# Last choice of slots: ScalarE makes all normalised rows, GpSimd the two products of the tables, tiles in four shares

## The chip, the cores and the metric

One core of one Trainium2 chip runs the kernel. The metric is the device time of one execution in microseconds; the kernel before has a median of 1891.32 us over three runs.

## The reference

The input x has 128 sequences of 64 rows with 128 features, 8192 rows in all. Each of two decoder layers adds three things to x, each computed from the layer-normalised x: self-attention, cross-attention with a context, and a layer of experts. The part that matters here is the last of the six, where each row goes to the one expert of eight with the highest score:

```python
def _L1_ffn_ref(x, wr, br, w1, b1, w2, b2):
    scores = jnp.einsum('bsh,he->bse', x, wr) + br
    expert_id = jnp.argmax(scores, axis=-1)
    h = jnp.einsum('bsh,ehf->ebsf', x, w1) + b1[:, None, None, :]
    h = jax.nn.gelu(h, approximate=False)
    y = jnp.einsum('ebsf,efh->ebsh', h, w2) + b2[:, None, None, :]
    one_hot = jax.nn.one_hot(expert_id, E, dtype=x.dtype)
    out = jnp.einsum('ebsh,bse->bsh', y, one_hot)
    return out
...
x = x + _L1_ffn_ref(_layernorm(x, axis=-1), L1_ffn_wr, L1_ffn_br, L1_ffn_w1, L1_ffn_b1, L1_ffn_w2, L1_ffn_b2)
```

The kernel does not compute all experts for all rows. It sorts the rows by expert into slots and gathers them.

## The kernel before, in words

The 8192 rows are 64 tiles of 128 rows (`NT = 64`), four tiles to a group (`GROUP = 4`). The program is a series of stages, each a `Block` with code for the five engines and a barrier of all engines at its end. Inside a stage the order on each engine is the order in which the code is written, and semaphores tie the engines together.

The function `chosen_slots` (L941 to L1177) is the stage before each expert layer and is used twice: with `top = 2` for the first layer (two experts a row, 16 tiles of slots) and with `top = 1` for the last layer (one expert a row, `NS = 71` tiles of slots). The tiles and tensors of both uses appear in the trace under the same names with the use's number left out (`c_xn`, `c_row_hot`). The last use is the one that the change is about. What its engines do there:

- SyncE loads two constant tables of bf16 into all partitions: `index` (2 MB, L1034) and `tile_number` (1.1 MB, L1037). Then it stores the normalised rows to HBM, one group at a time and by turns a group of ScalarE (L1042) and a group of GpSimd (L1044), and at the end waits until all stores have landed (L1045 to L1047).
- ScalarE and GpSimd make the normalised rows, 32 tiles each, one instruction a tile (L1057 and L1028), into a ring of three buffers of a group for each engine (`RING = 3`). A buffer is written again when its store has landed.
- VectorE finds each row's expert, ranks the rows inside the experts with the help of two matmuls (L1068, L1069), and so has each row's slot, split into a tile number and a place (`part`, L1142). Then, in two halves of 32 tiles, it makes two one-hots: `row_hot` (L1146), 128 places by 32 tiles, and `tile_hot` (L1148), 32 tiles by 71. From `tile_hot` it makes the two products `listed`, one with the tile's number (L1152) and one with the row's place (L1153), and signals `listed_ready` (L1154). Each of these instructions waits for the one before it (`op`). After the second half it compares the expert limits for `tile_expert` (L1163 to L1166).
- TensorE waits for `listed_ready` and then adds up, tile by tile, `row_hot` times `listed`: the table of which row stands in which slot, 64 matmuls of 142 columns, 32 behind each signal (L1074).
- VectorE copies that table and turns it into `gather_idx` and `scatter_idx` (L1169 to L1176). Then comes the barrier.

The next stage is `one_expert_ffn`. GpSimd issues 71 gathers, each of 128 rows of x with its normalised copy (L2255), TensorE multiplies them by the weights, ScalarE applies the gelu, and GpSimd scatters the results to the output (L2261).

Of the kernel before, what the change touches and what calls it, by code (L numbers as in the profile page):

```python
# [18 lines left out]
ALU = mybir.AluOpType  # L19
# [3 lines left out]
P = 128  # L23
# [12 lines left out]
GROUP = 4  # L36
# [54 lines left out]
def bc(ap, axis, n):  # L91

    return ap.unsqueeze(axis).to_broadcast([*ap.shape[:axis], n, *ap.shape[axis:]])
# [17 lines left out]
def group(g):  # L111

    return bass.ds(g * GROUP, GROUP)
# [828 lines left out]
def chosen_slots(nc, k, name, top, slots, xn_dram=None):  # L942
# [11 lines left out]
    NT = k.tiles  # L954
    NS = slots
    with ExitStack() as c:
# [5 lines left out]
        def sem(n):  # L962
            return new_sem(f"{name}_{n}")
# [18 lines left out]
        part = sb("part", [P, 2, top, NT], BF16)  # L982
        zeros = sb("zeros", [P, NE])
# [33 lines left out]
        @block.gpsimd  # L1017
        def _(pool):
            pool.memset(goes_on[:], 1.0).then_inc(goes_on_ready, 1)
            pool.wait_ge(goes_on_ready, 1)  # L1020
            pool.memset(goes_on[:, :, 0:1], 0.0).then_inc(goes_on_ready, 1)
            if xn is not None:
                for g in range(half_groups):
                    if g >= RING:
                        pool.wait_ge(pool_stored[g % RING], 16 * (g // RING))
                    for n in range(GROUP):
                        t = g * GROUP + n
                        op = pool.tensor_scalar(xn[:, 0, g % RING, n], k.x_res[:, t], k.ln_scale[:, t:t + 1],  # L1028
                                                k.ln_shift[:, t:t + 1], ALU.mult, ALU.add)
                    op.then_inc(pool_rows, 1)  # L1030

        @block.sync
        def _(sp):
            sp.dma_start(index[:].rearrange("p a t -> p (a t)"), k.in_index.to_broadcast([P, P * NT]))\  # L1034
                .then_inc(index_loaded, 16)
            if tile_number is not None:
                sp.dma_start(tile_number[:].rearrange("p t s -> p (t s)"), k.in_tile_number.to_broadcast([P, NT * NS]))\  # L1037
                    .then_inc(index_loaded, 16)
            if xn is not None:
                for g in range(half_groups):  # L1040
                    sp.wait_ge(act_rows, g + 1)
                    sp.dma_start(xn_dram[group(half_groups + g)].rearrange("n p c -> p n c"), xn[:, 1, g % RING])                        .then_inc(act_stored[g % RING], 16)  # L1042
                    sp.wait_ge(pool_rows, g + 1)
                    sp.dma_start(xn_dram[group(g)].rearrange("n p c -> p n c"), xn[:, 0, g % RING])                        .then_inc(pool_stored[g % RING], 16)  # L1044
                for n in range(RING):  # L1045
                    sp.wait_ge(act_stored[n], 16 * len(range(n, half_groups, RING)))
                    sp.wait_ge(pool_stored[n], 16 * len(range(n, half_groups, RING)))  # L1047

        @block.scalar
        def _(act):  # L1050
            if xn is not None:
                for g in range(half_groups):
                    if g >= RING:
                        act.wait_ge(act_stored[g % RING], 16 * (g // RING))
                    for n in range(GROUP):
                        t = (half_groups + g) * GROUP + n
                        op = act.activation(xn[:, 1, g % RING, n], k.x_res[:, t], ACT.Identity,  # L1057
                                            scale=k.ln_scale[:, t:t + 1], bias=k.ln_shift[:, t:t + 1])
                    op.then_inc(act_rows, 1)
            if top == 2:  # L1060
                act.wait_ge(d_ready, 1)
                act.activation(w[:, 1], w[:, 0], ACT.Exp).then_inc(e_ready, 1)

        @block.tensor
        def _(pe):
            flat = sel_bf[:].rearrange("p n e -> p (n e)")
            pe.wait_ge(sel_ready, 1)
            pe.matmul(ps_r[:, 0:NT * NE], k.before[:], flat, start=True, stop=True)  # L1068
            pe.matmul(ps_n[:, 0:NT * NE], k.ones_bf[:], flat, start=True, stop=True).then_inc(ranks_made, 1)  # L1069
            for n in range(top):  # L1070
                for half in range(2):
                    pe.wait_ge(listed_ready, 2 * n + half + 1)
                    for t in range(HALVES[half].start, HALVES[half].stop):
                        mm = pe.matmul(ps_l[:, 0:lists * NS], row_hot[n][:, :, t],  # L1074
                                       listed[n][:, t].rearrange("p l s -> p (l s)"),
                                       start=(n == 0 and t == 0), stop=(n == top - 1 and t == NT - 1))
            mm.then_inc(listed_made, 1)

        @block.vector
        def _(dve):  # L1080
# [63 lines left out]
            for n in range(top):  # L1144
                for half, of in enumerate(HALVES):
                    op(dve.tensor_tensor(row_hot[n][:, :, of], index[:, :, of], bc(part[:, 1, n, of], 1, P), ALU.is_equal))  # L1146
                    shape = [P, NT // 2, NS]
                    op(dve.tensor_tensor(tile_hot[:, of], bc(k.iota_s[:, 0:NS], 1, NT // 2),  # L1148
                                         part[:, 0, n, of].unsqueeze(2).to_broadcast(shape), ALU.is_equal))
                    number = (k.iota_s1[:, n * NT + of.start:n * NT + of.stop].unsqueeze(2).to_broadcast(shape) if top == 2 else  # L1150
                              tile_number[:, of])
                    op(dve.tensor_tensor(listed[n][:, of, 0], tile_hot[:, of], number, ALU.mult))  # L1152
                    op(dve.tensor_scalar(listed[n][:, of, 1], tile_hot[:, of], k.place[:], None, ALU.mult))  # L1153
                    dve.memset(zeros[:, 0:1], 0.0).then_inc(listed_ready, 1)  # L1154

            if top == 2:
                dve.wait_ge(e_ready, 1)
# [1483 lines left out]
```

## Time and profile before

| what | us |
|---|---|
| median of three runs (1889.29 to 1893.16) | 1891.32 |
| the profiled execution | 1892.67 |
| its span | 1890.8 |
| span from the last stage's barrier release to the next one's first gather | 1614.9 to 1652.7 |
| in 1614.9 to 1651.7: VectorE busy | 29.46 |
| in 1614.9 to 1651.7: GpSimd busy | 28.11 |
| in 1614.9 to 1651.7: ScalarE busy | 12.64 |
| in 1614.9 to 1651.7: TensorE busy | 8.71 |

Times in rows are microseconds from the start of the span unless they are marked as ns. PE is TensorE, PEld its weight loads, DVE VectorE, ACT ScalarE, POOL GpSimd, SPq SyncE's queue. A row of a timeline gives the start, the time, the engine, the line, the operation, output and inputs with their shapes, the number of instructions, and in brackets the idle time ahead with what ended it. An instruction of GpSimd or VectorE that has begun but is held back counts as busy, so a long instruction may be one that waits.

### The profile page before, as it was taken

The numbers are of one execution on the slowest core, as the hardware profiler recorded it, in microseconds if no ns is written. First come the engines' busy times: TensorE is split into PE (matmuls) and PEld (weight loads), VectorE is DVE, ScalarE is ACT, GpSimd is POOL, SyncE is SP. The second block draws the span as 40 slices with busy tenths as digits, with TensorE's granted clock in tenths as the row PEclk, the third lists the DMA queues.
The fourth block names the chain that finished last, engine by engine and source line by source line (L and its number), as shares of the span: only waits on it lengthen the run. The fifth ranks groups of instructions, "written<-read, shape, count | busy, mean of one in ns | idle before, by whom it ended". The sixth has DMA issues, their size and how long they took to land. (4 is left out here: it accounts for less than half of the span.)

```text
span 1890.8 us, 63683 instructions
## 1 busy us (share of the span) xinstructions
PE 1624.9 (86%) x24719; PEld 1369.9 (72%) x24719; DVE 1426.0 (75%) x3215; ACT 952.6 (50%) x2012; POOL 1406.3 (74%) x1253
## 2 busy tenths in 40 slices
PE   4999999999988364899999999999998689177776
PEld 2788888777778353777787888888887579167776
DVE  6888888888875824888999888888886756755554
ACT  3687878777763313444444434444443521244443
POOL 3778788888884554989999988888887258666654
PEclk9999999999998676999999999999999789588888
DMA  8000050000000413444443434434342265421211
GB/s 256 9 10 8 6 191 13 19 18 17 17 9 1 134 34 99 123 113 119 121 109 94 99 96 97 97 96 98 97 97 64 74 197 173 164 71 59 63 56 39
DMA packets 155072, 154.03 MB, mean 81 GB/s; under 512 B 37246, under 2 KB 106944, under 8 KB 154160
## 3 DMA queue, kind: packets, MB, share of 16 engines
q1 hardware_dynamic: 140528, 130.91, 25.5%
q0 software_dynamic: 6704, 15.61, 2.8%
q10 hardware_dynamic: 7696, 5.71, 1.1%
q8 instruction: 76, 1.25, 0.3%
q14 instruction: 68, 0.56, 0.1%
HBM read 58.77 MB, written 26.71 MB: 45 GB/s over the span
## 5 line engine op out<-in xcount | busy, mean ns | idle before, releaser
L1454 POOL TENSOR_TENSOR wa_rot<-wa_rot,wa_cross 128x1024 f32<-128x1024 f32 x128 | 304.7, 2381 | 52.9 <-DVE wa_cross L1666 52.5
L413 POOL TENSOR_TENSOR sa_sd<-sa_sd,sa_mx 128x1024 f32<-128x1024 f32 x128 | 245.0, 1914 | 87.3 <-DVE sa_mx L662 86.2
L1663 DVE TENSOR_TENSOR wa_rot<-wa_ps_qk,cos 128x1024 f32<-128x1024 f32 x128 | 155.7, 1217 | 42.4 <-PE wa_ps_qk L1520 42.4
L1619 ACT COPY wa_pt<-wa_ps_svt 128x1024 f32<-128x1024 f32 x64 | 64.9, 1014 | 228.5 <-PE wa_ps_svt L1556 228.5
L662 DVE TENSOR_REDUCE sa_mx<-sa_sd 128x16 f32<-128x1024 f32 x128 | 154.8, 1209 | 0.0
L1460 POOL TENSOR_TENSOR wa_sd<-wa_sd,wa_mx 128x1024 f32<-128x1024 f32 x64 | 121.8, 1903 | 37.3 <-DVE wa_mx L1679 37.3
L1520 PE MATMUL wa_ps_qk<-wa_xt,l_wk 128*128 128x128 f32 x1024 | 135.9, 288 | 12.1 <-DVE wa_cross L1666 12.0
L542 PEld LDWEIGHTS sa_ps_o<-sa_vbd,sa_pt 128*64 128x64 f32 x4096 | 136.6, 139 | 11.6 <-issue 8.1
L542 PE MATMUL sa_ps_o<-sa_vbd,sa_pt 128*64 128x18 f32 x4096 | 140.8, 211 | 1.8 <-DVE sa_o L691 1.8
L531 PE MATMUL sa_ps_st<-ident,sa_sd 128*128 128x128 f32 x1024 | 136.5, 277 | 4.5 <-DVE sa_sd L657 1.5
L1520 PE MATMUL wa_ps_qk<-wa_xt,l_wq 128*128 128x128 f32 x1024 | 134.2, 285 | 6.5 <-DVE wa_cross L1666 4.1
L609 ACT COPY sa_pt<-sa_ps_st 128x1024 f32<-128x1024 f32 x128 | 129.6, 1012 | 18.2 <-PE sa_ps_st L531 14.0
L420 POOL TENSOR_TENSOR sa_km<-sa_k,head_mask 128x512 f32<-128x512 f32 x128 | 133.0, 1039 | 5.3 <-ACT sa_k L591 5.0
L603 ACT ACTIVATE sa_sd<-sa_sd 128x1024 f32<-128x1024 f32 x128 | 136.4, 1066 | 0.0
L1520 PEld LDWEIGHTS wa_ps_qk<-wa_xt,l_wk 128*128 128x128 f32 x1024 | 123.5, 197 | 17.7 <-DVE wa_cross L1666 14.2
L1520 PEld LDWEIGHTS wa_ps_qk<-wa_xt,l_wq 128*128 128x128 f32 x1024 | 122.1, 195 | 13.7 <-issue 9.8
L1580 PE MATMUL wa_ps_o<-l_wo,wa_ot 128*128 128x128 f32 x1024 | 127.1, 278 | 5.1 <-ACT wa_ot L1625 5.1
L1465 POOL TENSOR_TENSOR wa_sd<-wa_sd,wa_rec 128x1024 f32<-128x1024 f32 x64 | 121.8, 1903 | 5.0 <-DVE wa_rec L1689 5.0
L1580 PEld LDWEIGHTS wa_ps_o<-l_wo,wa_ot 128*128 128x128 f32 x1024 | 121.1, 194 | 6.1 <-ACT wa_ot L1625 6.1
L1530 PE MATMUL wa_ps_svt<-l_wv,wa_xt 128*64 128x512 f32 x512 | 124.1, 605 | 0.0
L2261 POOL DMA_INDIRECT out_dram<-m_y,scatter_idx x71 | 71.6, 1008 | 70.2 <-DVE m_xb L2345 37.9
L2295 PE MATMUL m_y<-m_wt,m_hid 128*128 128x128 f32 x568 | 91.2, 311 | 36.3 <-issue 26.0
(313 smaller groups left out, 4311.1 us busy)
## 6 DMA issues: line engine op xcount, KB each, us to landing
wa_whole<-wa_rot SPq DMA_DIRECT2D x1024, 64.0 KB, 2.0
choice_dram<-sa_zero_rows SPq DMA_DIRECT2D x32, 256.0 KB, 3.4
choice<-choice_dram SPq DMA_DIRECT2D x32, 256.0 KB, 3.6
x_res<-in_x_dram SPq DMA_DIRECT2D x16, 256.0 KB, 6.9
sa_ctx_t<-in_ctx_t_dram SPq DMA_DIRECT2D x64, 64.0 KB, 1.8
c_index<-in_index_dram SPq DMA_DIRECT2D x2, 2048.0 KB, 7.9
xn_dram<-c_xn SPq DMA_DIRECT2D x16, 256.0 KB, 3.1
cs_ctx_t<-in_ctx_t_dram SPq DMA_DIRECT2D x16, 256.0 KB, 2.9
```

The costliest lines, as they stand in the source:

```text
L413: pool.tensor_tensor(sd[:, v % 4], sd[:, v % 4], mx[:, v % 4].unsqueeze(2).to_broadcast([P, H0, SEQ]), ALU.subtract).then_inc(sub_ready, 1)
L420: pool.tensor_tensor(km[:, v % 2], bc(k_sb[:, v % 2], 1, GRP), k.head_mask[:].to_broadcast([P, GRP, P]), ALU.mult).then_inc(km_ready, 1)
L531: mm = pe.transpose(pt_ps[:, m], flat[:, m], k.ident[:])
L542: mm = pe.matmul(o_ps[rows, 2 * m:2 * m + 2], pt[:, v % 2, m, rows], vbd[:, v, b, m], start=True, stop=True)
L603: act.activation(sd[:, v % 4], sd[:, v % 4], ACT.Exp, scale=scale).then_inc(p_ready, 1)
L609: act.copy(pt[:, v % 2], pt_ps).then_inc(pt_ready, 1)
L662: dve.tensor_reduce(mx[:, v % 4], sd[:, v % 4], AX.X, ALU.max).then_inc(mx_ready, 1)
L1454: pool.tensor_tensor(rot[n][:, v % 2], rot[n][:, v % 2], cross[n][:], ALU.add)\
L1520: mm = pe.matmul(ps_qk[:, half, j * P:(j + 1) * P], weight[:, half, j], xt[:, v], start=True, stop=True)
L1530: mm = pe.matmul(ps_svt[half * SEQ:(half + 1) * SEQ, b], xt[:, v, b * SEQ:(b + 1) * SEQ], k.l1_wv[:, half], start=True, stop=True)
L1580: mm = pe.matmul(ps_o[:, 0, 0], ot[:, v % 2, m], k.l1_wo[:, m], start=(m == 0), stop=(m == PAIRS - 1))
L1663: dve.tensor_tensor(rot[n][:, v % 2].rearrange("p f j t -> p (f j) t"), src.rearrange("p f j t -> p (f j) t"), bc(k.cos[:], 1, 2 * QUADS), ...
```

## The change

In the last use (`top == 1`) GpSimd makes no normalised rows; ScalarE makes all 64 tiles, and SyncE stores its 16 groups in one series. GpSimd makes the two products `listed` instead of VectorE. The 64 tiles go in four shares of 16 instead of two halves; VectorE makes for each share `tile_hot`, then `row_hot`, with a semaphore of its own each (`hot_ready`, `rows_ready`) and without waiting for itself in between. TensorE waits four times, for `listed_ready` and `rows_ready`. In the first use (`top == 2`) the halves and the rows stay as they are; only the first of the two products is no longer waited for by the second.

```diff
-        HALVES = [slice(0, NT // 2), slice(NT // 2, NT)]
+        SHARES = 2 if top == 2 else 4
+        TILES = [slice(n * NT // SHARES, (n + 1) * NT // SHARES) for n in range(SHARES)]
...
-        half_groups = NT // GROUP // 2
+        pool_groups = NT // GROUP // 2 if top == 2 else 0
+        act_groups = NT // GROUP - pool_groups
+        hot_ready, rows_ready = sem("hot_ready"), sem("rows_ready")
...
+            if top == 1:
+                pool.wait_ge(index_loaded, 32)
+                for share, of in enumerate(TILES):
+                    pool.wait_ge(hot_ready, share + 1)
+                    pool.tensor_tensor(listed[0][:, of, 0], tile_hot[:, of], tile_number[:, of], ALU.mult)
+                    pool.tensor_scalar(listed[0][:, of, 1], tile_hot[:, of], k.place[:], None, ALU.mult)\
+                        .then_inc(listed_ready, 1)
             if xn is not None:
-                for g in range(half_groups):
+                for g in range(pool_groups):
...
-                for g in range(half_groups):
+                for g in range(act_groups):
                     sp.wait_ge(act_rows, g + 1)
...
+                    sp.dma_start(xn_dram[group(pool_groups + g)].rearrange("n p c -> p n c"), xn[:, 1, g % RING])\
+                        .then_inc(act_stored[g % RING], 16)
+                    if g < pool_groups:
+                        sp.wait_ge(pool_rows, g + 1)
...
-                for half in range(2):
-                    pe.wait_ge(listed_ready, 2 * n + half + 1)
-                    for t in range(HALVES[half].start, HALVES[half].stop):
+                for share in range(SHARES):
+                    pe.wait_ge(listed_ready, SHARES * n + share + 1)
+                    if top == 1:
+                        pe.wait_ge(rows_ready, share + 1)
+                    for t in range(TILES[share].start, TILES[share].stop):
...
+                for of in TILES:
+                    shape = [P, NT // SHARES, NS]
+                    dve.tensor_tensor(tile_hot[:, of], bc(k.iota_s[:, 0:NS], 1, NT // SHARES),
+                                      part[:, 0, 0, of].unsqueeze(2).to_broadcast(shape), ALU.is_equal).then_inc(hot_ready, 1)
+                    dve.tensor_tensor(row_hot[0][:, :, of], index[:, :, of], bc(part[:, 1, 0, of], 1, P), ALU.is_equal)\
+                        .then_inc(rows_ready, 1)
```

On VectorE, in the last use, from the cast of `part` to the copy of the table, the rows before were:

```order
L1142 CAST c_part<-c_part_i 128x128
L1146 TENSOR_TENSOR c_row_hot<-c_index,c_part 128x128x32
L1148 TENSOR_TENSOR c_tile_hot<-iota_s,c_part 128x2272
L1152 TENSOR_TENSOR c_listed<-c_tile_hot,c_tile_number 128x32x71
L1153 TENSOR_SCALAR c_listed<-c_tile_hot,place 128x32x71
L1154 MEMSET c_zeros 128x1
...
L1163 TENSOR_TENSOR c_ge<-iota_s,c_small 128x568
L1165 TENSOR_REDUCE c_ids<-c_ge 128x71
L1166 TENSOR_SCALAR tile_expert<-c_ids 128x71
L1169 COPY c_table<-c_l 128x142
```

and with the change, on the same engine at the same place:

```order
L1158 CAST c_part<-c_part_i 128x128
L1179 TENSOR_TENSOR c_tile_hot<-iota_s,c_part 128x1136
L1181 TENSOR_TENSOR c_row_hot<-c_index,c_part 128x128x16
...
L1191 TENSOR_TENSOR c_ge<-iota_s,c_small 128x568
L1193 TENSOR_REDUCE c_ids<-c_ge 128x71
L1194 TENSOR_SCALAR tile_expert<-c_ids 128x71
L1197 COPY c_table<-c_l 128x142
```

The five rows from L1146 to L1154 stood there twice, the two from L1179 to L1181 stand there four times; the products have left this engine, and `tile_hot` now comes ahead of `row_hot`.

On GpSimd, in the last use, the 32 rows of L1028 (`TENSOR_SCALAR c_xn`) stood behind the two memsets. With the change there stands:

```order
L1022 MEMSET c_goes_on 128x512
L1024 MEMSET c_goes_on 128x8
L1029 TENSOR_TENSOR c_listed<-c_tile_hot,c_tile_number 128x16x71
L1030 TENSOR_SCALAR c_listed<-c_tile_hot,place 128x16x71
L1029 TENSOR_TENSOR c_listed<-c_tile_hot,c_tile_number 128x16x71
L1030 TENSOR_SCALAR c_listed<-c_tile_hot,place 128x16x71
L1029 TENSOR_TENSOR c_listed<-c_tile_hot,c_tile_number 128x16x71
L1030 TENSOR_SCALAR c_listed<-c_tile_hot,place 128x16x71
L1029 TENSOR_TENSOR c_listed<-c_tile_hot,c_tile_number 128x16x71
L1030 TENSOR_SCALAR c_listed<-c_tile_hot,place 128x16x71
```

Eight instructions of 16 tiles by 71 slots have taken the place of 32 of 128 by 128, and each pair waits for a `tile_hot` of VectorE. ScalarE's row of `c_xn` in the last use reads x64 where it read x32.

## Rows read from the trace of the kernel before

**Rows 1.** Waits of SyncE's queue, 1614 to 1652: us, times, longest
```profile
SPq L1044 <- POOL c_xn L1028: 18.4, 7, 6.6
SPq L1047 <- DMA xx_dram<-c_xn: 1.8, 1, 1.8
```
**Rows 2.** Timeline: the last store, and the next stage's first gather
```profile
1649.12 0.36 SPq L1044 DMA_DIRECT2D xx_dram<-c_xn  x1
...
1652.73 1.09 POOL L2255 DMA_INDIRECT m_xg<-xx_dram,gather_idx  x1 [3.63 <-SPq L2220]
```
**Rows 3.** Timeline of VectorE, last choice of slots
```profile
1627.95 2.29 DVE L1146 TENSOR_TENSOR c_row_hot<-c_index,c_part 128x4096 bf16<-128x4096 bf16 x1
1630.28 2.66 DVE L1148 TENSOR_TENSOR c_tile_hot<-iota_s,c_part 128x2272 bf16<-128x2272 f32 x1
1632.97 1.48 DVE L1152 TENSOR_TENSOR c_listed<-c_tile_hot,c_tile_number 128x2272 bf16<-128x2272 bf16 x1
1634.49 0.88 DVE L1153 TENSOR_SCALAR c_listed<-c_tile_hot,place 128x2272 bf16<-128x2272 bf16 x1
1635.41 2.41 DVE L1146 TENSOR_TENSOR c_row_hot<-c_index,c_part 128x4096 bf16<-128x4096 bf16 x1
...
1642.99 0.87 DVE L1163 TENSOR_TENSOR c_ge<-iota_s,c_small 128x568 f32<-128x568 f32 x1
...
1646.98 0.31 DVE L1169 COPY c_table<-c_l 128x142 f32<-128x142 f32 x1 [1.90 <-PE c_l L1074]
...
1648.38 0.37 DVE L1176 TENSOR_TENSOR scatter_idx<-c_id_i,c_ids 128x71 uint32<-128x71 int32 x1
```
**Rows 4.** Timeline of GpSimd beside it
```profile
1628.23 2.33 POOL L1028 TENSOR_SCALAR c_xn<-x_res,ln_scale,ln_shift 128x128 f32<-128x128 f32 x1 [5.70 <-DMA xx_dram<-c_xn]
1630.55 2.71 POOL L1028 TENSOR_SCALAR c_xn<-x_res,ln_scale,ln_shift 128x128 f32<-128x128 f32 x1
...
1634.75 0.94 POOL L1028 TENSOR_SCALAR c_xn<-x_res,ln_scale,ln_shift 128x128 f32<-128x128 f32 x1
```
**Rows 5.** Tile c_xn, 1614 to 1652: ns min/median/max of one; landing of its stores
```profile
L1028 POOL TENSOR_SCALAR c_xn<-x_res,ln_scale,ln_shift x32: 442/458/2714, 1615.9 to 1648.7; 128x128 f32<-128x128 f32 x32
...
DMA to landing us min/median/max: 2.1/3.2/10.8
```
**Rows 6.** Other work of GpSimd: groups (busy us, mean ns), and tile cs_cs (ns min/median/max)
```profile
L1454 POOL TENSOR_TENSOR wa_rot<-wa_rot,wa_cross 128x1024 f32<-128x1024 f32 x128 | 304.7, 2381 | 52.9 <-DVE wa_cross L1666 52.5
L1460 POOL TENSOR_TENSOR wa_sd<-wa_sd,wa_mx 128x1024 f32<-128x1024 f32 x64 | 121.8, 1903 | 37.3 <-DVE wa_mx L1679 37.3
L2042 POOL TENSOR_TENSOR cm_prod<-xt_all,cm_w_rows 128x512 f32<-128x512 f32 x14 | 17.8, 1270 | 4.5 <-DMA cm_w_rows<-w_dram 4.5
...
L1816 POOL TENSOR_SCALAR cs_cs<-xt_all,l_wcq,l_w_q x16: 767/768/966, 1481.8 to 1518.3; 128x512 f32<-128x512 f32 x16
```
**Rows 7.** Timeline of the stage before, GpSimd and VectorE side by side
```profile
1562.47 1.28 POOL L2049 TENSOR_TENSOR cm_feat<-cm_feat,xt_all 128x512 f32<-128x512 f32 x1 [0.40 <-ACT cm_feat L2131]
...
1563.52 0.77 DVE L2171 TENSOR_TENSOR cm_feat<-xt_all,cm_q2c 128x512 f32<-128x512 f32 x1
...
1563.70 1.72 POOL L2055 TENSOR_TENSOR cm_xb<-x_res,l_bl 128x512 f32<-128x512 f32 x1
```
**Rows 8.** Timeline of TensorE: the products behind the second signal
```profile
1643.13 3.75 PE L1074 MATMUL c_l<-c_listed,c_row_hot 128*128 128x142 bf16 x32 [3.65 <-DVE c_zeros L1154]
```
**Rows 9.** Timeline of ScalarE: the first rows, and those behind the first stores
```profile
1614.96 4.73 ACT L1057 ACTIVATE c_xn<-x_res,ln_shift,ln_scale 128x128 f32<-128x128 f32 x12 [15.90 <-PEq L1960]
1627.41 6.26 ACT L1057 ACTIVATE c_xn<-x_res,ln_shift,ln_scale 128x128 f32<-128x128 f32 x16 [7.73 <-DMA xx_dram<-c_xn]
```
**Rows 10.** Timeline: end of the first choice of slots, and its first gather
```profile
672.02 0.18 DVE L1176 TENSOR_TENSOR scatter_idx<-c_id_i,c_ids 128x16 uint32<-128x16 int32 x1
...
673.63 1.19 POOL L1215 DMA_INDIRECT m_xg<-xn_dram,gather_idx  x1 [19.20 <-issue]
```

More of the change, by code:

```diff
@@ L1039, in _ @@
             if xn is not None:
-                for g in range(half_groups):
+                for g in range(act_groups):
                     sp.wait_ge(act_rows, g + 1)
-                    sp.dma_start(xn_dram[group(half_groups + g)].rearrange("n p c -> p n c"), xn[:, 1, g % RING])                        .then_inc(act_stored[g % RING], 16)
-                    sp.wait_ge(pool_rows, g + 1)
-                    sp.dma_start(xn_dram[group(g)].rearrange("n p c -> p n c"), xn[:, 0, g % RING])                        .then_inc(pool_stored[g % RING], 16)
+                    sp.dma_start(xn_dram[group(pool_groups + g)].rearrange("n p c -> p n c"), xn[:, 1, g % RING])\
+                        .then_inc(act_stored[g % RING], 16)
+                    if g < pool_groups:
+                        sp.wait_ge(pool_rows, g + 1)
+                        sp.dma_start(xn_dram[group(g)].rearrange("n p c -> p n c"), xn[:, 0, g % RING])\
+                            .then_inc(pool_stored[g % RING], 16)
                 for n in range(RING):
-                    sp.wait_ge(act_stored[n], 16 * len(range(n, half_groups, RING)))
-                    sp.wait_ge(pool_stored[n], 16 * len(range(n, half_groups, RING)))
+                    sp.wait_ge(act_stored[n], 16 * len(range(n, act_groups, RING)))
+                    if pool_groups:
+                        sp.wait_ge(pool_stored[n], 16 * len(range(n, pool_groups, RING)))
         @block.scalar
@@ L1051, in _ @@
             if xn is not None:
-                for g in range(half_groups):
+                for g in range(act_groups):
                     if g >= RING:
@@ L1055, in _ @@
                     for n in range(GROUP):
-                        t = (half_groups + g) * GROUP + n
+                        t = (pool_groups + g) * GROUP + n
                         op = act.activation(xn[:, 1, g % RING, n], k.x_res[:, t], ACT.Identity,
@@ L1143, in _, with rows_of @@
             dve.wait_ge(index_loaded, 16 if top == 2 else 32)
[L1144 to L1154, printed above, removed]
+            def rows_of(n, of):
+                op(dve.tensor_tensor(row_hot[n][:, :, of], index[:, :, of], bc(part[:, 1, n, of], 1, P), ALU.is_equal))
@@ new lines, in lists_of @@
+            def lists_of(n, of, number):
+                dve.tensor_tensor(listed[n][:, of, 0], tile_hot[:, of], number, ALU.mult)
+                op(dve.tensor_scalar(listed[n][:, of, 1], tile_hot[:, of], k.place[:], None, ALU.mult))
+                dve.memset(zeros[:, 0:1], 0.0).then_inc(listed_ready, 1)
+            if top == 2:
+                shape = [P, NT // SHARES, NS]
+                for n in range(top):
+                    for of in TILES:
+                        rows_of(n, of)
+                        op(dve.tensor_tensor(tile_hot[:, of], bc(k.iota_s[:, 0:NS], 1, NT // SHARES),
+                                             part[:, 0, n, of].unsqueeze(2).to_broadcast(shape), ALU.is_equal))
+                        lists_of(n, of, k.iota_s1[:, n * NT + of.start:n * NT + of.stop].unsqueeze(2).to_broadcast(shape))
+            else:
+                for of in TILES:
+                    shape = [P, NT // SHARES, NS]
+                    dve.tensor_tensor(tile_hot[:, of], bc(k.iota_s[:, 0:NS], 1, NT // SHARES),
+                                      part[:, 0, 0, of].unsqueeze(2).to_broadcast(shape), ALU.is_equal).then_inc(hot_ready, 1)
+                    dve.tensor_tensor(row_hot[0][:, :, of], index[:, :, of], bc(part[:, 1, 0, of], 1, P), ALU.is_equal)\
+                        .then_inc(rows_ready, 1)
```

## The prediction

> **What bounds the kernel now.** The change touches the stage that chooses the slots of the last expert layer, and that stage has a barrier at each end, so the question is what arrives last at its second barrier. I read the waits of the DMA queue first. SyncE waits 18.4 us in seven pieces for GpSimd's normalised rows, and only 1.8 us, once, for a store to land after that [rows 1]. The last store is issued at 1649.12, and the next stage's first gather starts at 1652.73, which is 3.61 us later [rows 2]. The stage therefore ends with GpSimd's rows. Then I read VectorE. Its last instruction of the stage begins at 1648.38 and takes 0.37, so it is done at 1648.75 [rows 3]. The first use of the function, in the first layer, does end with VectorE, and there 1.43 us pass from the end of that instruction (672.20) to the gather (673.63) [rows 10]. By that VectorE alone would allow a gather at 1650.2 here, 2.5 us before the real one, so a faster GpSimd could give 2.5 us at most.
>
> Why GpSimd is late stands in its timeline. A row of 128x128 takes 0.44 us at its fastest [rows 5], but at 1628.23 one takes 2.33 and the next 2.71 [rows 4]. They end at 1630.56 and 1633.26, each 0.31 to 0.32 us behind the end of a VectorE instruction (1630.24 and 1632.94) [rows 3]. So while VectorE makes its tables, GpSimd gets one instruction through per VectorE instruction. **The block works in the other direction too.** The second one-hot of rows starts at 1635.41 while GpSimd is busy until 1635.69, and it takes 2.41 where the first took 2.29 [rows 3, 4]; from 1635.69 to its end at 1637.82 is 2.13 for 4096 elements. In the stage before, a VectorE product starts at 1563.52 beside a GpSimd product that ends at 1563.75, and GpSimd's next instruction, there since 1563.70, ends at 1565.42, after 1.72 instead of about 1.27 [rows 6, 7]: VectorE ran until 1564.29, then GpSimd 1.13. I read this as: of these instructions only one runs at a time, and they take turns.
>
> **The change, part by part.** (1) GpSimd loses its 32 rows here. Its 20 late rows no longer hold the stage. (2) ScalarE makes 64 rows instead of 32. Sixteen take 6.26 us, 0.39 each; it makes twelve at once and then waits for the first store, until 1627.41 [rows 9]. That store sits behind the two table loads, which are not changed, so 1627.41 stays. The other 52 rows take 52 x 0.39 = 20.3, to 1647.7. The ring of three buffers allows 4.6 us for a store that takes about 0.4 to issue and 2.1 to 3.2 to land [rows 2, 5], so I expect no further wait; with 3.61 from the last issue to the gather the ScalarE side gives a gather at about 1651.3, **1.4 us earlier** than now. That is the floor of what the change can give. The stores stay sixteen on SyncE, now in one series.
>
> (3) VectorE loses the two products of the tables, 1.48 + 0.88 twice, and its two remaining kinds come in quarters. The hot of tiles takes 2272 elements in 2.38 (1630.56 to 1632.94), so 1.19 for 1136; the hot of rows 2.13 for 4096, so 1.07 for 2048 [rows 3, 4]. Four of each are 9.0, and 0.16 to begin (2.29 less 2.13).
>
> (4) GpSimd gets eight instructions with 1136 elements each. This shape and type are not in the trace on GpSimd. A product of two full inputs takes 1.27 for 512 and 2.38 for 1024 [rows 6], 2.17 ns an element, so 2.62 for 1136; where the second input repeats along the row, 1.90 for 1024 [rows 6], so about 2.1 for 1136. With one input and a scalar it takes 0.44 for 128 and 0.77 for 512 [rows 5, 6], 0.86 ns an element, so 1.31. These rows are all fp32. The new operands are bf16; half the time (1.3 and 0.65) is my lower bound, from halved bytes, and the fp32 price the upper. I take the fp32 price of two full inputs, as that is the nearest row: both inputs are full there too. While an instruction queues behind VectorE some of its start-up is hidden: 1.13 against 1.27, and 0.31 against 0.44 [rows 4, 5, 7]. So 2.48 + 1.18 = 3.66, four times, **14.6 us**.
>
> (5) What lies beside what. The products of a share wait for that share's hot, and GpSimd has the first at about 1629.3. If the two engines take turns, none of the 14.6 is hidden by VectorE's 9.2; VectorE's comparison of the expert limits (0.60 net of its waiting [rows 3, 4]) falls in before GpSimd's last instruction. The last share is listed at 1627.95 + 9.2 + 14.6 + 0.6 = 1652.3. Now the lists are complete at about 1643.0 [rows 3].
>
> (6) TensorE waits four times instead of twice, and for the row one-hots as well, which are there long before. Behind the last signal stand 16 products instead of 32. The 32 take 3.75 [rows 8], so 16 take 1.87 less: from the first of the last batch at 1643.13 to the copy at 1646.98 is 3.85 [rows 3, 8], less 1.87 leaves 1.98. The first three shares' products lie inside the waiting. Then follow the copy and the indices, 1646.98 to 1648.75 = 1.77 [rows 3], which wait for TensorE and are now last, and 1.43 to the gather [rows 10]. With 0.1 from signal to product that is 5.3 behind the lists: 1652.3 + 5.3 = 1657.6. Against 1652.73 that is **+4.9 us**. The comparison of the limits, its reduce and the expert of each tile stay hidden beside GpSimd and TensorE; without that cover they would cost about 2 us.
>
> (7) In the first use of this function (two choices) the same work remains; one product no longer waits for itself, which saves 0.03 four times [rows 3], 0.1 us. Two more semaphores only move one range clear. After the gather nothing is changed, so the shift goes to the end of the run one to one.
>
> The sum: +4.9 - 0.1 = +4.8. The profiled execution took 1892.67, 1.35 above the median of the runs, 1891.32; on the profiled one that gives 1897.5, on the median **1896.1 us**.
>
> **Where a rule weighs.** The rows show VectorE held back by GpSimd for at most about 0.3 us at a time, because GpSimd's instructions were that short. Whether it is held for all of a 2.5 us product no row shows; if VectorE broke in, GpSimd would run beside it and the whole would be as in rival 2. The Trainium skill ("SBUF — State Buffer", section "SBUF: two separate sides") says that the pair of ports that the two engines share is an exclusive lock, held for the whole instruction by whichever starts first, with the other fully blocked. By that rule it is the +4.9, by a lock that only short instructions show it is -1.4. The turns in [rows 3, 4, 7] agree with the rule as far as they go.
>
> **Rivals.** 1, the bf16 product is nearer to the cheaper kind: 1.95 behind VectorE instead of 2.48, 4 x 0.53 = 2.1 less, so +2.7, 1894.0. For it: of two rows of equal size on GpSimd one is 20% faster when one input needs less reading. Against it: the two inputs are full here. 2, **no slower**: GpSimd's eight products cost half (bf16), or run beside VectorE. Then the lists are complete by 1645.0, from 1629.3 + 4 x (2.62 + 1.31), or by 1652.3 - 7.3; the gather could start at 1650.3, and ScalarE's last store decides, 1651.3. That is -1.4 and the 0.1, 1889.8. It decides from the point where the lists are ready before 1646.0. For it: ScalarE's row side is really faster than GpSimd's. Against it: the 2.33 and 2.71 [rows 4]. 3, the row one-hot with 16 tiles in a run instead of 32 loses half its rate: 1.07 more, four times, +9.1, 1900.4. For it: the runs in memory are halved. Against it: VectorE's product of the tables, which writes in runs of 71, has the same rate, 2272 in 1.19 us (1633.26 to 1634.45) [rows 3, 4].
>
> **Chances.** The forecast 0.5, rival 1 0.22, rival 2 0.18, rival 3 0.10. A measurement of this kernel can tell about 0.2%, 3.8 us, from no change: slower is above 1895.1, faster below 1887.5. The forecast lies 1.0 us above the first line, and with medians that spread by a microsecond or two three quarters of it count as slower; of rival 1 a quarter, of rival 3 nearly all: 0.375 + 0.055 + 0.10 = 0.53. Faster than 1887.5 is below the floor of part 2 and would need noise: 0.04. The rest, 0.43, is no change. The range goes from rival 2 to short of rival 3, 1889.5 to 1899.5; the forecast's own range is 1894.5 to 1898.
>
> **What would show it.** Right: GpSimd's eight instructions in the window behind the cast take 2.5 us and more by turns with VectorE's; VectorE's eight are stretched to the length of the GpSimd instruction before them; TensorE waits last for GpSimd's list; the stage's last wait is VectorE's, and SyncE's stores have landed before; the gather starts near 1657.6. Wrong: eight GpSimd instructions of under 2 us each, VectorE's at 1.2 and 1.1 without stretching, the row one-hot above 1.5, ScalarE's rows still waiting for stores after 1630, or a next stage that changes its length.

## The result and the profile after

The changed kernel takes **1902.93 us** (median of 8 runs, 1900.58 to 1904.54) against 1891.45 before in the same measurement (8 runs, 1889.29 to 1894.76): ratio 1.0059, 95% interval 1.0048 to 1.007. It is slower, as forecast, but by 11.5 us (9.1 to 13.2 by the interval) where the prediction had 4.8, and so it lies above the range.

The profiled execution of the changed kernel has a span of 1907.7, and the stage begins 8 us later in it than in the profile of before; over the nine profiles that are compared here the start lies anywhere from 1614.96 to 1622.94, so absolute times are not compared. The yardstick is the **stage**: from ScalarE's first normalised row to the first gather of the next stage. Before that is 1652.73 - 1614.96 = 37.8 us [rows 2, 9]. GpSimd's timeline of the changed kernel over the stage, and the gather (start, duration, instruction, idle time before it):

```profile
1637.15 3.17 POOL L1029 TENSOR_TENSOR c_listed<-c_tile_hot,c_tile_number 128x1136 bf16<-128x1136 bf16 x1 [13.26 <-DVE c_tile_hot L1179]
1640.31 5.30 POOL L1030 TENSOR_SCALAR c_listed<-c_tile_hot,place 128x1136 bf16<-128x1136 bf16 x1
1645.59 3.23 POOL L1029 TENSOR_TENSOR c_listed<-c_tile_hot,c_tile_number 128x1136 bf16<-128x1136 bf16 x1
1648.79 5.29 POOL L1030 TENSOR_SCALAR c_listed<-c_tile_hot,place 128x1136 bf16<-128x1136 bf16 x1
1654.06 3.11 POOL L1029 TENSOR_TENSOR c_listed<-c_tile_hot,c_tile_number 128x1136 bf16<-128x1136 bf16 x1
1657.15 3.65 POOL L1030 TENSOR_SCALAR c_listed<-c_tile_hot,place 128x1136 bf16<-128x1136 bf16 x1
1660.77 2.37 POOL L1029 TENSOR_TENSOR c_listed<-c_tile_hot,c_tile_number 128x1136 bf16<-128x1136 bf16 x1
1663.11 3.16 POOL L1030 TENSOR_SCALAR c_listed<-c_tile_hot,place 128x1136 bf16<-128x1136 bf16 x1
1671.29 1.09 POOL L2283 DMA_INDIRECT m_xg<-xx_dram,gather_idx  x1 [5.02 <-SPq L2248]
```

VectorE beside it:

```profile
1635.66 1.34 DVE L1179 TENSOR_TENSOR c_tile_hot<-iota_s,c_part 128x1136 bf16<-128x1136 f32 x1
1636.92 1.22 DVE L1181 TENSOR_TENSOR c_row_hot<-c_index,c_part 128x2048 bf16<-128x2048 bf16 x1
1638.05 3.47 DVE L1179 TENSOR_TENSOR c_tile_hot<-iota_s,c_part 128x1136 bf16<-128x1136 f32 x1
1641.44 1.21 DVE L1181 TENSOR_TENSOR c_row_hot<-c_index,c_part 128x2048 bf16<-128x2048 bf16 x1
1642.58 4.02 DVE L1179 TENSOR_TENSOR c_tile_hot<-iota_s,c_part 128x1136 bf16<-128x1136 f32 x1
1646.52 3.37 DVE L1181 TENSOR_TENSOR c_row_hot<-c_index,c_part 128x2048 bf16<-128x2048 bf16 x1
...
1654.88 2.89 DVE L1191 TENSOR_TENSOR c_ge<-iota_s,c_small 128x568 f32<-128x568 f32 x1
1657.81 0.74 DVE L1193 TENSOR_REDUCE c_ids<-c_ge 128x71 f32<-128x568 f32 x1
1658.59 2.27 DVE L1194 TENSOR_SCALAR tile_expert<-c_ids 128x71 int32<-128x71 f32 x1
1668.58 0.31 DVE L1197 COPY c_table<-c_l 128x142 f32<-128x142 f32 x1 [7.72 <-PE c_l L1090]
```

The stage is 1671.29 - 1622.94 = 48.35 us long (first row of the ScalarE fence below), **10.6 more than before**. The two timelines interlock: GpSimd's first product ends at 1640.32, 2.18 behind VectorE's end at 1638.14; VectorE's hot of tiles, which takes 1.34 with GpSimd idle, then ends at 1641.52, 1.20 later; GpSimd's scalar product ends at 1645.61, 2.96 behind VectorE's end at 1642.65. The last two GpSimd rows have VectorE out of the way (but for the first 0.09 us, to 1660.86), so they are plain prices: 2.37 for the product of two tables (2.62 was taken) and **3.16 for the product with the scalar (1.31 was taken)**. From VectorE's first row to GpSimd's last end (1666.27) are 30.6 us.

TensorE, ScalarE and SyncE's waits in the same stretch, first the last batch in TensorE's timeline:

```profile
1666.33 2.14 PE L1090 MATMUL c_l<-c_listed,c_row_hot 128*128 128x142 bf16 x16 [3.33 <-POOL c_listed L1030]
```

ScalarE's timeline:

```profile
1622.94 4.73 ACT L1071 ACTIVATE c_xn<-x_res,ln_shift,ln_scale 128x128 f32<-128x128 f32 x12 [15.91 <-PEq L1988]
1635.25 13.97 ACT L1071 ACTIVATE c_xn<-x_res,ln_shift,ln_scale 128x128 f32<-128x128 f32 x36 [7.58 <-DMA xx_dram<-c_xn]
1649.41 6.28 ACT L1071 ACTIVATE c_xn<-x_res,ln_shift,ln_scale 128x128 f32<-128x128 f32 x16 [0.18 <-DMA xx_dram<-c_xn]
```

The waits of SyncE's queue (total, times, longest):

```profile
SPq L1052 <- ACT c_xn L1071: 24.6, 16, 7.1
...
SPq L1059 <- DMA xx_dram<-c_xn: 0.2, 1, 0.2
```

TensorE waits for GpSimd's list ahead of this batch, as it does ahead of the three before it. ScalarE is done at 1655.69, 32.75 behind its first row, and SyncE waits 0.2 us for the last stores where it waited 1.8 and, for GpSimd's rows, 18.4 before [rows 1]. The stores are no longer the end of the stage; GpSimd's lists are.

### The profile page after: what moved, and what is told of

The parts are those of the page before. It is cut to its first block and busy times, and to the rows that moved or that the text cites. A ratio compares the mean times of both kernels' runs of the same rounds, so it can differ in the third digit from the quotient of the medians.

```text
span 1907.7 us, 63692 instructions
## 1 busy us (share of the span) xinstructions
PE 1628.5 (85%) x24719; PEld 1372.1 (72%) x24719; DVE 1433.0 (75%) x3213; ACT 964.8 (51%) x2044; POOL 1408.1 (74%) x1229
## 5 line engine op out<-in xcount | busy, mean ns | idle before, releaser
L542 PEld LDWEIGHTS sa_ps_o<-sa_vbd,sa_pt 128*64 128x64 f32 x4096 | 136.6, 139 | 11.5 <-issue 8.1
L1548 PEld LDWEIGHTS wa_ps_qk<-wa_xt,l_wq 128*128 128x128 f32 x1024 | 122.3, 196 | 13.5 <-issue 9.7
L2323 PE MATMUL m_y<-m_wt,m_hid 128*128 128x128 f32 x568 | 91.2, 312 | 36.8 <-issue 23.3
```

Of the source, the lines that this page charges most:

```text
L542: mm = pe.matmul(o_ps[rows, 2 * m:2 * m + 2], pt[:, v % 2, m, rows], vbd[:, v, b, m], start=True, stop=True)
L1548: mm = pe.matmul(ps_qk[:, half, j * P:(j + 1) * P], weight[:, half, j], xt[:, v], start=True, stop=True)
L2323: mm = pe.matmul(ps_y[v % 2][:, 0:P], hid[:, v % 2, f], w2[:, v % 4, f], start=(f == 0), stop=(f == FF - 1))
```

## Experiments

The ratios are against the kernel before on the same chip; the stage is read from each run's profile. The two runs of prices, e1 and e9, are read for single durations only.

| run | stage, us | against before | ratio, 95% interval |
|---|---|---|---|
| before | 37.8 | | |
| the change, first measurement | 48.4 | +10.6 | 1.0059, 1.0048 to 1.007 |
| e8, the change again | 48.3 | +10.6 | 1.0065, 1.0051 to 1.0079 |
| e2, ScalarE's rows alone | 36.8 | -1.0 | 0.9996, 0.9982 to 1.001 |
| e4, without GpSimd, four shares | 36.6 | -1.2 | 0.9998, 0.9985 to 1.0011 |
| e3, scalar product on VectorE | 37.8 | 0.0 | 0.9995, 0.9981 to 1.0008 |
| e5, scalar product with two operations | 40.9 | +3.2 | 1.0021, 1.0009 to 1.0032 |
| e7, unrelated work on GpSimd | 44.4 | +6.6 | 1.0035, 1.0021 to 1.0048 |
| e6, twelve rows on GpSimd | 33.5 | -4.3 | 0.9975, 0.996 to 0.9989 |

**e1, prices.** My theory after the result: the engines take turns as predicted, and only the price of the scalar product was wrong. What makes it dear was open.

```diff
+                alone(pool.tensor_tensor(probe[:, :, 1], hot16, number16, ALU.mult))
...
+                alone(pool.tensor_scalar(flat16[:, 0:16 * NS], hot_flat, k.place[:], None, ALU.mult))
+                alone(pool.tensor_scalar(flat16[:, 0:16 * NS], hot_flat, k.place[:], k.place[:], ALU.mult, ALU.add))
+                alone(pool.tensor_scalar(flat32, x_flat, k.place[:], None, ALU.mult))
+                alone(pool.tensor_scalar(flat32, x_flat, k.place[:], k.place[:], ALU.mult, ALU.add))
...
+                alone(pool.tensor_scalar(flat16[:, 0:16 * NS], hot_flat, 3.0, None, ALU.mult))
```

> The changed kernel, with 21 more GpSimd instructions on scratch behind its last list of the stage, each alone and waiting for its own end; they add work that no output needs, so the time of the whole means nothing and only their own durations count. All have 1136 elements per partition. In the changed kernel the product with the scalar took 3.16 us where I had taken 1.31, and the product of two tables 2.37. Theory A, the place of the output: the scalar product writes runs of 71 bf16 that begin 142 bytes behind the start of each pair of rows, and any operation that writes there costs more. Then the product of two tables written there takes over 3 us, and the scalar product takes about 1.3 us when written to the first list, to one unbroken run, or to rows of 72. Theory B, the type: a scalar product with bf16 operands takes about 3 us wherever it is written, and one with fp32 operands 1.2 to 1.4. Theory C, the form: with one operation (a product and nothing behind it) it takes about 3 us in either type, and with two operations (a product and a sum, as in the normalised rows) 1.2 to 1.4; or with a scalar read from memory 3 us and with a constant 1.3. The product of two unbroken tables is 2.3 to 2.6 under all three, in fp32 as in bf16.

The view of one tile, c_xn, which serves as the scratch (ns min/median/max, start; L1053 is the form in the change, and the others stand in the order of the diff):

```profile
L1053 POOL TENSOR_SCALAR c_xn<-c_tile_hot,place x1: 3159/3159/3159, 1670.9 to 1670.9; 128x1136 bf16<-128x1136 bf16 x1
L1054 POOL TENSOR_TENSOR c_xn<-c_tile_hot,c_tile_number x1: 2330/2330/2330, 1674.1 to 1674.1; 128x1136 bf16<-128x1136 bf16 x1
...
L1056 POOL TENSOR_SCALAR c_xn<-c_tile_hot,place x1: 3157/3157/3157, 1679.8 to 1679.8; 128x1136 bf16<-128x1136 bf16 x1
L1057 POOL TENSOR_SCALAR c_xn<-c_tile_hot,place x1: 1282/1282/1282, 1683.1 to 1683.1; 128x1136 bf16<-128x1136 bf16 x1
L1058 POOL TENSOR_SCALAR c_xn<-x_res,place x1: 3157/3157/3157, 1684.4 to 1684.4; 128x1136 f32<-128x1136 f32 x1
L1059 POOL TENSOR_SCALAR c_xn<-x_res,place x1: 1282/1282/1282, 1687.7 to 1687.7; 128x1136 f32<-128x1136 f32 x1
...
L1062 POOL TENSOR_SCALAR c_xn<-c_tile_hot x1: 3083/3083/3083, 1695.6 to 1695.6; 128x1136 bf16<-128x1136 bf16 x1
```

Theory C holds, and A and B fall. With one operation 3.16 us, in bf16 and in fp32, into runs of 71 or unbroken; with a second operation behind the first, 1.28 in either type. A constant in place of the scalar from memory changes 0.07. The product of two tables takes 2.33 when written to the second list, so the place of the output is no cause either. Two parts of the expectation missed: theory C's other form, that a constant in place of the scalar would make it cheap, and an fp32 product of tables as dear as the bf16 one; that took 2.08, with one table as both inputs.

**e9, sizes.** A rate or a charge for each instruction?

```diff
+                alone(pool.tensor_scalar(scratch[:, 0:128], x_flat[:, 0:128], k.place[:], None, ALU.mult))
+                alone(pool.tensor_scalar(scratch[:, 0:128], x_flat[:, 0:128], k.place[:], 1.0, ALU.mult, ALU.mult))
...
+                alone(pool.tensor_scalar(scratch[:, 0:1136], x_flat[:, 0:1136], k.place[:], None, ALU.add))
```

> The changed kernel with twelve more GpSimd products on scratch behind its last list, each alone; they add work that no output needs, and only their own durations count. With 1136 elements one operation took 3.16 us and two took 1.28. Theory: the difference is a rate, 2.6 to 2.75 ns an element with one operation against 0.86 to 1.0 with two. Then 128 elements take 0.55 with one and 0.44 with two, 512 take 1.55 and 0.77, and 1536 take 4.2 and 1.65; one operation that adds in place of multiplying takes the same 3.1 to 3.2, and two operations with constants the same 1.2 to 1.3. Rival: it is a fixed charge of 1.9 us for an instruction with one operation, so 128 elements take 2.3 and 512 take 2.65.

The same view; the lines go in pairs of one and of two operations, for 128 and for 1536 elements, then one operation that adds:

```profile
L1044 POOL TENSOR_SCALAR c_xn<-x_res,place x1: 602/602/602, 1670.2 to 1670.2; 128x128 f32<-128x128 f32 x1
L1045 POOL TENSOR_SCALAR c_xn<-x_res,place x1: 375/375/375, 1670.9 to 1670.9; 128x128 f32<-128x128 f32 x1
...
L1048 POOL TENSOR_SCALAR c_xn<-x_res,place x1: 4157/4157/4157, 1673.8 to 1673.8; 128x1536 f32<-128x1536 f32 x1
L1049 POOL TENSOR_SCALAR c_xn<-x_res,place x1: 1544/1544/1544, 1678.0 to 1678.0; 128x1536 f32<-128x1536 f32 x1
L1050 POOL TENSOR_SCALAR c_xn<-x_res,place x1: 3171/3171/3171, 1679.7 to 1679.7; 128x1136 f32<-128x1136 f32 x1
```

A rate: (4157 - 602) / 1408 = **2.52 ns an element with one operation**, (1544 - 375) / 1408 = **0.83 with two**, and start-ups of some 0.28 and 0.27. Adding costs what multiplying does. Both rates lie a little below the theory's ranges, and the rival's fixed charge is out: 128 elements take 0.60 with one operation, not 2.3.

**e5, two operations.** The change, with a second operation (times 1.0) in GpSimd's product with the scalar.

```diff
-                    pool.tensor_scalar(listed[0][:, of, 1], tile_hot[:, of], k.place[:], None, ALU.mult)\
+                    pool.tensor_scalar(listed[0][:, of, 1], tile_hot[:, of], k.place[:], 1.0, ALU.mult, ALU.mult)\
```

> The changed kernel with one word more: GpSimd's product with the scalar gets a second operation that changes nothing (times 1.0), as the run of prices showed 1.28 us with two operations and 3.16 with one. If that price is the whole of what I missed: VectorE 9.2 + GpSimd 4 x (2.21 + 1.15) = 13.4 + the comparison of the limits 0.6 = 23.2 from the first one-hot to the last list instead of 30.7; the stage falls by 7.5 us, from 48.4 to 40.9, against 37.8 before. The time is 3.1 us above before (about what my prediction said for the whole change, +4.8), ratio 1.0016 to 1.0025. Rival: the scalar product's price is only part, and the handing over between the engines, or VectorE's order at the lock, holds the rest; then the stage stays above 43 us and the ratio above 1.003.

GpSimd's timeline of its last share, and the gather:

```profile
1650.12 2.35 POOL L1029 TENSOR_TENSOR c_listed<-c_tile_hot,c_tile_number 128x1136 bf16<-128x1136 bf16 x1
1652.45 1.20 POOL L1030 TENSOR_SCALAR c_listed<-c_tile_hot,place 128x1136 bf16<-128x1136 bf16 x1
1658.67 1.09 POOL L2283 DMA_INDIRECT m_xg<-xx_dram,gather_idx  x1 [5.01 <-SPq L2248]
```

The scalar product takes 1.20, the lists are complete 23.2 us behind the first one-hot (1630.45 to 1653.65) as expected, the stage is 1658.67 - 1617.73 = 40.9 and the ratio 1.0021. Of the stage's 10.6 us, 7.4 hung on this one operand.

**e3, scalar product on VectorE.** GpSimd keeps the product of two tables.

```diff
-                    pool.tensor_tensor(listed[0][:, of, 0], tile_hot[:, of], tile_number[:, of], ALU.mult)
-                    pool.tensor_scalar(listed[0][:, of, 1], tile_hot[:, of], k.place[:], None, ALU.mult)\
+                    pool.tensor_tensor(listed[0][:, of, 0], tile_hot[:, of], tile_number[:, of], ALU.mult)\
                         .then_inc(listed_ready, 1)
...
-                    dve.tensor_tensor(row_hot[0][:, :, of], index[:, :, of], bc(part[:, 1, 0, of], 1, P), ALU.is_equal)\
+                    dve.tensor_tensor(row_hot[0][:, :, of], index[:, :, of], bc(part[:, 1, 0, of], 1, P), ALU.is_equal)
+                    dve.wait_ge(hot_ready, share + 1)
+                    dve.tensor_scalar(listed[0][:, of, 1], tile_hot[:, of], k.place[:], None, ALU.mult)\
                         .then_inc(rows_ready, 1)
```

> The change with one product taken back: the product with the scalar runs on VectorE behind the share's two one-hots, GpSimd keeps the product of two tables. If the two engines take turns and the scalar product's price on GpSimd is what I missed: VectorE 9.2 + 4 x 0.45 = 11.0, GpSimd 4 x 2.21 = 8.8, the comparison of the limits 0.6: lists complete 20.5 us behind VectorE's first one-hot instead of 30.7, so the time is 1902.9 - 10.2 = 1892.7, about 1 us above before (1891.4 to 1894). Rival: the loss does not hang on that product but on every handing over between the engines (eight before, four now), each about 1 us; then half of the 11.5 us is left, 1897.

VectorE's timeline of one share:

```profile
1632.18 1.34 DVE L1178 TENSOR_TENSOR c_tile_hot<-iota_s,c_part 128x1136 bf16<-128x1136 f32 x1
1633.44 1.22 DVE L1180 TENSOR_TENSOR c_row_hot<-c_index,c_part 128x2048 bf16<-128x2048 bf16 x1
1634.57 2.59 DVE L1182 TENSOR_SCALAR c_listed<-c_tile_hot,place 128x1136 bf16<-128x1136 bf16 x1
```

The scalar product, 0.51 on VectorE with GpSimd idle (in e4), stretches to 2.59: it waits out GpSimd's product. A share lasts 4.9 us, all four 19.65 against the 20.5 expected, and the stage is as long as before: about 1 us less than I had expected. With four handings over left, half of the loss would have stayed if they were its cause; nothing stayed.

**e2, ScalarE's rows alone**, and **e4, the same in four shares**: the products stay on VectorE, in the order of before (the hot of rows first, each instruction waiting for the one ahead), and GpSimd is idle in the stage. e2 also sets the shares back to two.

```diff
-                    pool.tensor_tensor(listed[0][:, of, 0], tile_hot[:, of], tile_number[:, of], ALU.mult)
-                    pool.tensor_scalar(listed[0][:, of, 1], tile_hot[:, of], k.place[:], None, ALU.mult)\
-                        .then_inc(listed_ready, 1)
...
+                    lists_of(n, of, tile_number[:, of] if top == 1 else
```

> One part of the change alone: ScalarE makes all 64 normalised rows, and everything else is as before the change (both products of the tables on VectorE, tiles in two halves); GpSimd is idle in the stage. If my reading is right that only GpSimd's products made the loss, ScalarE's rows end 41 us behind the start of the stage, the last store has landed 3.6 us behind that and the stage ends there: the first gather 1.1 to 1.4 us earlier than before, the time 1890.0 to 1890.4, ratio 0.999 to 1.000. VectorE's one-hots and products of a half fall from 2.29 + 2.66 + 1.48 + 0.88 to about 2.1 + 2.4 + 1.2 + 0.8, since GpSimd takes no turns. Rival: part of the 11.5 us comes from ScalarE (64 rows through three buffers, sixteen stores in a series); then the time is over 1893 and ScalarE waits for stores after the first stall.

> The change without GpSimd: ScalarE makes all rows, the tiles go in four shares, and both products are on VectorE; GpSimd is idle in the stage. By the turns: VectorE's chain is 9.2 + 4 x (0.6 to 0.75 + 0.45) = 13.5 to 14, lists complete 17 us earlier than in the changed kernel, and the stage ends with ScalarE's last store: first gather 1.1 to 1.4 us earlier than before, 1890.0 to 1890.4, the same as with two halves. Rival: the four shares themselves cost (smaller instructions, more signals): a chain of over 16 us, and the time above that of the two halves by over 1 us.

VectorE's timeline of one share of e4, with nothing on GpSimd:

```profile
1632.28 1.23 DVE L1152 TENSOR_TENSOR c_row_hot<-c_index,c_part 128x2048 bf16<-128x2048 bf16 x1
1633.54 1.34 DVE L1163 TENSOR_TENSOR c_tile_hot<-iota_s,c_part 128x1136 bf16<-128x1136 f32 x1
1634.92 0.76 DVE L1155 TENSOR_TENSOR c_listed<-c_tile_hot,c_tile_number 128x1136 bf16<-128x1136 bf16 x1
1635.59 0.51 DVE L1156 TENSOR_SCALAR c_listed<-c_tile_hot,place 128x1136 bf16<-128x1136 bf16 x1
```

Both products of a share cost VectorE 0.76 + 0.51 = 1.3 us; on GpSimd they cost 2.2 + 3.0 in turns. Four shares take 15.4 us, and in both kernels the gather starts 3.4 us behind ScalarE's last row, so ScalarE's side ends the stage. That is the floor of -1.4 in part (2) of the prediction, measured as -1.0 and -1.2; in the time of the whole it is within what can be told from no change. ScalarE's rows end 33 us behind the start of the stage (the 41 in e2's expectation is a slip), after a second wait for a store of 0.5 us in both. So neither ScalarE's 64 rows nor the four shares bring the loss. The shares are not free, though: VectorE's chain takes 15.4 us in e4, where 13.5 to 14 was expected, and 13.9 in e2 with two halves; here ScalarE's side hides the difference. In e2 the two hots of a half take 2.29 and 2.52, where 2.1 and 2.4 were expected.

**e7, unrelated work.** Do the engines take turns by themselves, or does the handing over cost?

```diff
+                pool.wait_ge(listed_ready, 1)
+                for n in range(4):
+                    pool.tensor_scalar(scratch, x_flat, k.place[:], None, ALU.mult).then_inc(step, 1)
+                    pool.wait_ge(step, n + 1)
```

> The kernel with both products on VectorE in four shares, and on GpSimd four products with the scalar (fp32, one operation, on data that nothing else of the stage writes, into scratch that nothing reads) begun when the first share is listed. They add work that no output needs. If the two engines take turns whatever they work on, the four, of about 3.0 us each, push VectorE's remaining three shares back by 12: the last list comes 27.5 us behind the first one-hot instead of 15.4, the gather 45 us behind the start of the stage instead of 36.6, the time 7.5 us above before, ratio 1.004. Rival: what costs in the change is the handing over of a share from one engine to the other; then instructions that hand nothing over cost nothing: 36.6, ratio 0.999.

GpSimd's four products, and VectorE's timeline from its second share's hot of tiles on:

```profile
1632.31 14.86 POOL L1031 TENSOR_SCALAR c_xn<-x_res,place 128x1136 f32<-128x1136 f32 x4 [15.81 <-DVE c_zeros L1165]
...
1633.38 4.01 DVE L1171 TENSOR_TENSOR c_tile_hot<-iota_s,c_part 128x1136 bf16<-128x1136 f32 x1
1637.42 3.39 DVE L1163 TENSOR_TENSOR c_listed<-c_tile_hot,c_tile_number 128x1136 bf16<-128x1136 bf16 x1
1640.73 3.41 DVE L1164 TENSOR_SCALAR c_listed<-c_tile_hot,place 128x1136 bf16<-128x1136 bf16 x1
1644.18 3.87 DVE L1160 TENSOR_TENSOR c_row_hot<-c_index,c_part 128x2048 bf16<-128x2048 bf16 x1
```

Four VectorE instructions, one for each of GpSimd's, are stretched by 2.67, 2.63, 2.90 and 2.65 over their 1.34, 0.76, 0.51 and 1.22 of e4: 10.9 us in all, where 12 was expected. Against e4 the stage grows by 7.8 only, as VectorE had about 3.3 us to spare there before ScalarE's side. No share is handed over between the engines here; the instructions take turns though they work on different data.

**e8, the change again**, as a yardstick:

> The changed kernel once more, beside the others on the same chip, as the yardstick for them: ratio 1.005 to 1.007, the stage 48.4 us from ScalarE's first row to the first gather.

It gave 48.3 us and 1.0065, as the table shows.

**e6, twelve rows on GpSimd.** What the runs point to: GpSimd works only while VectorE has no large tables to make.

```diff
-        pool_groups = NT // GROUP // 2 if top == 2 else 0
+        pool_groups = NT // GROUP // 2 if top == 2 else 3
```

(on top of e4.)

> The kernel with both products on VectorE in four shares, ScalarE 52 rows and GpSimd the first twelve (three groups, one for each of its buffers), which it makes at the start of the stage, before VectorE's tables. ScalarE's last store then lands 4.7 us earlier, so its side allows a gather 31.9 us behind the start of the stage; VectorE's chain (12.7 to its first table, 15.4 for four shares, 3.8 to the last index, 1.4 to the gather) allows 33.3 and decides. Against 37.8 before that is -4.5 us, ratio 0.9976 (0.997 to 0.9985). Rival: GpSimd's twelve rows take turns with VectorE's small operations ahead of the tables and push the chain back by what they last, 5 us; then nothing is won against the kernel with no rows on GpSimd, ratio 0.9995.

GpSimd's timeline:

```profile
1619.15 6.66 POOL L1031 TENSOR_SCALAR c_xn<-x_res,ln_scale,ln_shift 128x128 f32<-128x128 f32 x12
1651.72 1.09 POOL L2267 DMA_INDIRECT m_xg<-xx_dram,gather_idx  x1 [25.92 <-SPq L2232]
```

The twelve rows end at 1625.81, before VectorE's tables begin at 1631.22, and push those back by only 0.3 us (13.0 behind the start of the stage against 12.7 in e4). VectorE's chain now ends the stage, as expected: 1651.72 - 1618.22 = 33.5 where 33.3 was expected, and the ratio is **0.9975**: faster than both kernels.

## Why the prediction was wrong

**The step that failed is part (4), the price of GpSimd's product with a scalar**: "with one input and a scalar ... 0.86 ns an element, so 1.31". It is 3.16. The 0.86 came from the normalised rows and from the tile cs_cs [rows 5, 6]; both multiply and add in one instruction. The product of the change has one operation, and that form is three times dearer an element (e1, e9). All three rivals passed over it: none had a dearer product with a scalar, and I bounded its price from above by the two-operation row.

The price stood in the trace of before. The layer norm's small steps on GpSimd come in both forms; grouped by line with shapes kept apart (busy us, mean ns), in the kernel before:

```profile
L213 POOL TENSOR_SCALAR ln_part<-mean_var 128x48 f32<-128x48 f32 x1 | 0.3, 338 | 0.1
...
L213 POOL TENSOR_SCALAR ln_part<-mean_var 128x12 f32<-128x12 f32 x1 | 0.2, 250 | 0.1
...
L212 POOL TENSOR_SCALAR ln_part<-mean_var 128x48 f32<-128x48 f32 x1 | 0.2, 231 | 0.1
...
L212 POOL TENSOR_SCALAR ln_part<-mean_var 128x12 f32<-128x12 f32 x1 | 0.2, 199 | 0.1
```

Line 213 has one operation: 88 ns for 36 elements more, 2.44 ns each. Line 212 has two: 32 ns, 0.89 each. From line 213, 1136 elements would have been about 3.0 us. I had chosen the nearest row by size, and it had to be chosen by form.

The other steps, by number:
- (1) and the floor of (2) held in the main: the stores no longer end the stage, and without GpSimd's products the stage is 1.0 to 1.2 us shorter (e2, e4; -1.4 said). Part (2) expected no further wait of ScalarE for a store; there is one, of 0.18 us in the change and 0.5 in e2 and e4.
- (3) 9.2 us for VectorE's one-hots: 1.34 and 1.22 alone, 1.20 and 1.07 when they have queued behind a GpSimd instruction (1641.52 - 1640.32 and 1649.89 - 1648.82). Held; so rival 3 is out, the one-hot of rows with 16 tiles in a run keeps its rate (2.29 for 4096, 1.22 for 2048).
- (4) the product of two tables: 2.37 alone and 2.2 in turns, where 2.62 and 2.48 were taken; -1.1 over four. The 2.2 lies halfway between the 2.48 that was taken and rival 1's 1.95, so rival 1 was half right about this product. bf16 does not halve it (2.33 against 2.08 for an fp32 table times itself in e1), and the products do not run beside VectorE's one-hots (the two timelines of the result), so rival 2 is out.
- (5) the turns held (e7), though not as strictly as expected: of VectorE's eight one-hots four are stretched, not all eight, and so are the comparison and the row of `tile_expert` behind them. The sum held too: 9.2 + 4 x (2.2 + 2.96) + 0.6 = 30.4, measured 30.6. With the cheap form e5 measures 23.2, where the prediction had 24.4 from the first one-hot to the last list, and 1.0021 for the whole, where its 4.8 us are 1.0025.
- (6) 5.3 us from the last list to the gather: 1671.29 - 1666.27 = 5.0.
- (7) the first use of the function, from GpSimd's first memset to the gather: 42.8 before, 42.4 after; -0.4 where -0.1 was said.

From +4.9 to +10.6: the scalar product 4 x (2.96 - 1.18) = +7.1, the product of two tables -1.1, the tail -0.3, and VectorE begins its tables 0.3 earlier (12.7 behind the start of the stage instead of 13.0). The sum is +5.4 of the 5.7; most of the rest is that the last two scalar products took 3.03 (1657.77 to 1660.80) and 3.13 (1663.14 to 1666.27) and not 2.96. Nothing outside the stage is needed for the whole: the stage's 10.6 and (7)'s -0.4 make 10.2, inside the interval of 9.1 to 13.2. Where the other 1.3 us up to the 11.5 of the medians would lie, if they are real, one profile of each kernel does not tell.

The Trainium skill ("SBUF — State Buffer", section "SBUF: two separate sides") says that the lock on the ports that the two engines share is held for the whole instruction and the other engine is blocked. e7 agrees: stretches of 2.6 to 2.9 us beside GpSimd instructions that take 3.16 alone (e1).

## What to carry to other kernels

Take a price from a row of the same form, the number of operations in the instruction included, and only then of the nearest size; two small rows of the right form give a rate that a large row of another form does not. Work moved to GpSimd while VectorE makes tables is added to VectorE's chain at GpSimd's price, here 5.2 us a share for 1.3, so GpSimd is best given what it can finish before VectorE's large instructions begin (e6). If a product with a scalar must run there, a second operation that changes nothing brings it from 3.16 to 1.20 us at 1136 elements (e5).

## What was not expected of the hardware

GpSimd's tensor_scalar runs at 2.52 ns an element with one operation and 0.83 with two. The Trainium skill ("GPSIMD Engine Reference", section "3.1 Elementwise — side-by-side cycle accounting") states 1.03 cycles an element for bodies of up to two operations, an estimate of 0.86 ns at its 1.2 GHz. The form with two operations agrees; the form with one does not, and there the measurement decides. What the engine does differently for the one operation no run here shows, and it stays open.

Not every VectorE instruction waits its turn. The reduce of line 1193 lies at 1657.81 inside GpSimd's scalar product (1657.15 to 1660.80) and takes 0.74, the same as with GpSimd idle in e7, while the two around it are stretched: the comparison from 0.75 to 2.89, and the last from 0.20 to 2.27. The Trainium skill ("SBUF — State Buffer", section "SBUF: two separate sides") counts as competitors of GpSimd the VectorE instructions in a two-port mode and those with two inputs in SBUF. The reduce has one input, and its row agrees with that. One input alone does not free an instruction: the row of `tile_expert` and e3's scalar product (0.51 alone, 2.59 beside GpSimd) have one as well. Which instructions run in such a mode no run here shows.

GpSimd and VectorE do not alternate strictly. Behind GpSimd's product that ends at 1640.32 VectorE got two instructions through, the hot of tiles (to 1641.52) and the hot of rows at its own 1.21; behind the scalar product that ends at 1645.61 only one (to 1646.60), and the next was stretched to 3.37. The sum of part (5) needs only that one of the two runs at a time, not strict turns.
